# Cross-attention and expert kernel: x2 transposed beside the first shift rows one beat later, front stages moved, W1 loaded in one go, shift rows sent by ScalarE

## The chip, the cores and the metric

One core of a Trainium2 chip runs the whole kernel. The metric is the device time in microseconds of one execution, lower is better. TensorE (PE; PEld for its weight loads), VectorE (DVE), ScalarE (ACT), GpSimd (POOL) and SyncE (SP) run side by side and wait for each other through semaphores. SyncE and ScalarE issue the DMAs.

## The reference

Eight batches of 256 tokens of width 128 pass through cross-attention with 16 heads of 8, and then through a layer of eight experts of which two are chosen per token:

```python
x = x + mha(layernorm(x), ctx, ctx, Wq, bq, Wk, bk, Wv, bv, Wo, bo)   # 16 heads, softmax over 256 keys
n = layernorm(x)
probs = softmax(n @ Wr + br)                 # 8 experts
cw = top-2 of probs, scattered to 8 columns
h = relu(n @ W1[e] + b1[e])                  # 128 -> 256, all e
x = x + sum_e cw[e] * (h @ W2[e] + b2[e])    # 256 -> 128
```

## The kernel before

Each batch (two tiles of 128 tokens) goes through some twenty stages. Time is cut into **beats**: every engine runs a loop over the same beat numbers, and a stage with number k of batch n stands in beat 4n + k (`at(t, beat)`; `during` for stages that last four beats). So the batches follow each other at four beats, and one beat holds parts of up to five batches. The order of work inside a beat is the order of the `if` blocks in an engine's loop; nothing reorders it.

In beat 4n + 0 to 3 TensorE makes the scores once for their row maxima (`maxima`, VectorE reduces them to `negm`). GpSimd splits the negated maxima into two parts, TensorE transposes these (`shift_transposes`, half 0 in beat 4n + 2, half 1 in 4n + 4), ScalarE copies them to `shift_rows` (`take_shift`), and a DMA writes them as further rows of `Qs`, so that the second scores (`SCORES`, beats 4n + 3 to 6) come out with the maximum taken off. ScalarE makes the exponentials `probs`, TensorE multiplies them with `v_pad` (`values`). Heads are transposed and divided (beat 7), then `ctxT`, the output projection and the residual (8), `x2n` (ScalarE, end of 8; for batch 0 in beat 9), `x2_transposes` and `router` (9), the combining weights (GpSimd's `combine_weights` in 9, `weight_transposes` and `store_weights` in 10, from where SyncE broadcasts them through DRAM into `cw_b`), the hidden products (`hidden`, four beats from 11) and the down products (`down`, from 12), then the output (16). `late` and `experts` add one beat from batch `LATE` = 4 on, so beat 27 has no hidden products.

A VectorE gate turns each hidden product into `g_t`, ScalarE copies it to `g_hi`, GpSimd subtracts to `g_lo`, and the down product uses both; each product is three passes of rounded parts. Hidden products and maxima share three PSUM banks in turn (`turn_order`, `turn_taken`): a hidden product waits for the gate or the maximum three uses before.

The **front stages** of batches 4 to 7 (`later`) stand in earlier beats: statistics, `xn`, input transposes (`IN_T`), query/key/value projection (`PROJECT`), taking them on ScalarE and stacking them by DMAs of SyncE (`STACK`). Batches 0 to 3 (`early`) are done in beats 0 to 2 and before. All small transposes and projections share one PSUM bank `misc` (`take_bank` waits for the use before). `load_down` loads W2, `load_hidden` a quarter of W1 in each of beats 4 to 7; both are split in beats 5 to 9 (`weights_high` on ScalarE, `weights_low` on GpSimd).

Of the kernel before, what the change touches and what calls it, by code (L numbers as in the profile page):

```python
# [8 lines left out]
ACT = mybir.ActivationFunctionType  # L9
AX = mybir.AxisListType  # L10

B, S, D = 8, 256, 128
H, DK = 16, 8
E, DF = 8, 256
P = 128
NT = S // P
TILES = E * DF // P
HG = 8
# [8 lines left out]
QUAD = 4  # L27
# [1 line left out]

STATS, NORM, IN_T, PROJECT, STACK, LOAD_CTX, LOAD_X, ADD_BIAS = -10, -9, -7, -6, -5, -10, -13, -6
MAXIMA, SHIFTS, SCORES, VALUES = 0, (2, 4), 3, 4
HEADS, CONTEXT, X2_T, ROUTER, COMBINED = 7, 8, 9, 9, 10
HIDDEN, DOWN, BIAS2, OUT = 11, 12, 14, 16

EARLY = 4

LATE = 4
FIRST_BEAT, LAST_BEAT = 0, BEATS * (B - 1) + OUT + 1  # L40
LAST_MAXIMA = BEATS * (B - 1) + 3
ENDING = BEATS * (B - 1) + HEADS
SPREAD = 4

FIRST_SHIFTS = 2
FIRST_ADDED = EARLY
LOADS_QK_BIAS, LOADS_W2, LOADS_TAIL = 2, 4, 4
FIRST_WEIGHTS = slice(0, 2), slice(2, E)
# [1 line left out]
LAST = B - 1  # L50
PICK_STEPS = 2
SPLITS, SPLIT_HI_FROM, SPLIT_LO_FROM = 4, 5, 6
BIAS_SUM, FOLD_BIAS, LOAD_W1 = range(3, 7), 7, 4
BUSY_IDENT, BUSY_LOADS, BUSY_STACK, BUSY_BEATS = 6, 4, 8, 2


# [20 lines left out]
def before_last(t, beat):  # L77


    b = at(t, beat)  # L80
    return b if b and b.n < B - 1 else None
# [112 lines left out]
def xattn_moe(nc, x, ctx_in, Wq, bq, Wk, bk, Wv, bv, Wo, bo, Wr, br, W1, b1, W2, b2, out):  # L194
    es = ExitStack()
    with es:
# [255 lines left out]
        def _(sp):  # L452
# [30 lines left out]
            def load_small():  # L483
                sp.dma_start(wo[:, :], Wo).then_inc(wtail_loaded, 16)
                sp.dma_start(bo_b[:, 0, :], bo.broadcast_to([P, D])).then_inc(wtail_loaded, 16)
                sp.dma_start(bv_col[:, :], bv.rearrange("o d -> d o")).then_inc(bv_loaded, 16)
                sp.dma_start(br_b[:, 0, :], br.broadcast_to([P, E])).then_inc(wtail_loaded, 16)
                sp.dma_start(wr[:, :], Wr).then_inc(wtail_loaded, 16)

            def load_down():  # L490
                sp.dma_start(w2_in, W2).then_inc(w2_loaded, 16)
# [1 line left out]
                for k in range(2):  # L493
                    sp.dma_start(b2_in[k * E:(k + 1) * E, :], b2).then_inc(w2_loaded, 16)

            def load_hidden(k):
                rows = slice(k * TILES // SPLITS, (k + 1) * TILES // SPLITS)
                sp.dma_start(w1_in[:, rows, :], W1[:, rows, :]).then_inc(w1_loaded, 16)

            def stack(b):  # L500


                if b.n >= QK_BUFS:
                    sp.wait_ge(s_ready, H // 2 * (b.n - QK_BUFS + 1))
                    sp.wait_ge(zero_rows_ready, 1)
                    sp.dma_start(Qs[b.buf][3::4, :, :].bitcast(F32), zero_rows[:, :, :]).then_inc(stacked[b.buf], 16)
                else:
                    sp.wait_ge(q_rows_ready, b.n + 1)
                    sp.wait_ge(k_rows_ready, b.n + 1)
                sp.wait_ge(qk_hi_ready, 2 * b.n)  # L510
                stack_whole(Qs, q_hi, (0, 1), b.buf, b.par)
                stack_whole(Ks, k_hi, (0, 2), b.buf, b.par)
                sp.wait_ge(qk_lo_ready, 2 * b.n)
                stack_whole(Qs, q_lo, (2,), b.buf, b.par)
                stack_whole(Ks, k_lo, (1,), b.buf, b.par)
# [27 lines left out]
            load_down()  # L543
            stack(Batch(1))
            stack(Batch(2))
            for t in beats:
                if t == SCORES + 2:

                    sp.wait_ge(p_ready, HG + 1)
                    stack(Batch(EARLY - 1))  # L550
                if 0 <= t - LOAD_W1 < SPLITS:
                    sp.wait_ge(p_ready, QUAD * (t - SCORES))
                    load_hidden(t - LOAD_W1)
                b = late(t, OUT)
                if b:
                    sp.wait_ge(out_ready, b.n + 2)
                    sp.dma_start(out[:, b.rows(), :], x_all[:, b.rows(), :]).then_inc(stored, 16)
                b = later(t, LOAD_CTX)
                if b:

                    sp.wait_ge(inT_ps, b.n - 1)
                    load_context(b, c_loaded)
                b = later(t, STACK)
                if b:
                    stack(b)
                for half in range(2):
                    b = at(t, SHIFTS[half])
                    if b and b.n >= FIRST_SHIFTS:
                        shift(b, half)
                b = at(t, COMBINED)  # L570
                if b:
                    broadcast_weights(b)
                b = later(t, LOAD_X)
                if b:
                    if b.n > EARLY:
                        sp.wait_ge(stat_ready[0], b.n)
                    load_x(b, x_loaded)
            sp.wait_ge(stored, 16 * B)

# [182 lines left out]
        def _(act):  # L762
# [11 lines left out]

            def take_shift(b, half):
                act.wait_ge(shift_ps[half], b.n + 1)
                act.activation(shift_rows[:, half, :], misc[0:2 * HG, half * S:half * S + S], ACT.Copy).then_inc(shift_ready[half], 1)
                if b.n < FIRST_SHIFTS:
                    g = group_of(b, half)
                    act.wait_ge(shift_ready[half], b.n + 1)  # L780
                    act.dma_start(Qs[b.buf][64 * g + 3:64 * g + 64:16, :, :].bitcast(F32),
                                  shift_rows[:, half, :].bitcast(F32)).then_inc(shifts_in[half], 16)
# [394 lines left out]
        def _(pe):  # L1177
# [10 lines left out]
            def take_bank(*uses):  # L1188
                for before, of in last_use:
                    pe.wait_ge(*taken[before](of))  # L1190
                last_use[:] = uses

            def transpose(dst, src):
                return pe.transpose(dst, src, ident[0:src.shape[0], 0:src.shape[0]])  # L1194

            def shift_transposes(b, half):
                pe.wait_ge(parts_ready[half], b.n + 1)
                for t in range(NT):
                    last = transpose(misc[0:2 * HG, half * S + t * P:half * S + (t + 1) * P],
                                     negm_parts[:, half, t, :, :, :].rearrange("p b a q -> p (b a q)").bitcast(F32))  # L1200
                last.then_inc(shift_ps[half], 1)

# [62 lines left out]
                last.then_inc(v_ps, 1)  # L1265

            def x2_transposes(b):
                take_bank(("x2T", b))
                pe.wait_ge(x2n_ready, NT * b.n + NT)
                for t in range(NT):  # L1270
                    last = transpose(misc[:, t * P:(t + 1) * P], x2n[:, t, :])
                last.then_inc(x2T_ps, 1)
# [196 lines left out]
            for t in beats:  # L1469
# [4 lines left out]
                if v:  # L1474
                    values(v, vq)
                uses = [(name, of) for name, of in (("ctxT", before_last(t, CONTEXT)), ("shift1", at(t, SHIFTS[1])),
                                                    ("cwT", before_last(t, COMBINED)), ("shift0", at(t, SHIFTS[0]))) if of]
                if uses:
                    take_bank(*uses)
                b = at(t, SHIFTS[1])  # L1480
# [2 lines left out]
                b = before_last(t, CONTEXT)  # L1483
                if b:
                    context_transposes(b)
                b = at(t, SHIFTS[0])
                if b:
                    shift_transposes(b, 0)
# [3 lines left out]
                b = late(t, OUT)  # L1492
                if b and t <= ENDING:
                    out_transposes(b)
                b = before_last(t, X2_T)
                if b:
                    x2_transposes(b)
                b = early(t, 1)
                if b:
                    query_key(b)  # L1500
# [86 lines left out]
```

## Time and profile before

| what | us |
|---|---|
| median of 3 runs | 264.89 |
| lowest and highest | 264.34, 266.52 |
| the profiled execution | 266.29 |
| its span, first to last instruction | 264.5 |

The profile is one execution; times inside it count from the span's start, and the execution took 1.8 us more than its span. Busy times of TensorE overlap, since its products are pipelined, and their ends are modelled: a TensorE that shows busy is not one at its peak. Beats are not marked in the trace. Their starts are read off TensorE: beat t starts with the first scores product of its first block (eight products for the maxima and eight for the second scores make one block, two blocks a beat).

### The profile page before, as it was taken

To read this page: it belongs to the slowest core of one execution; us is meant where nothing else is said; L and a number is where in the kernel's file an instruction comes from. 1 tells how busy PE (TensorE), PEld (TensorE's weight loads), DVE (VectorE), ACT (ScalarE), POOL (GpSimd) and SP (SyncE) were. 2 spreads that over 40 slices of the span, in tenths; PEclk is the share of its full clock that TensorE was granted. 3 is DMA by queue.
4 is the path that set the end of the run, shared out by engine and by line. 5 is a ranking of instruction groups with operands and counts; after the bars stand their busy time and mean duration, and the time that the engine had idled before them with its cause. 6 is when DMAs were issued, how large, how long until landed. Compare 5 with 4: busy or idle time off the path is not lost.

```text
span 264.5 us, 6241 instructions
## 1 busy us (share of the span) xinstructions
PE 233.3 (88%) x2188; PEld 181.6 (69%) x2188; DVE 191.0 (72%) x482; ACT 181.8 (69%) x453; POOL 158.9 (60%) x335
## 2 busy tenths in 40 slices
PE   6785886959889999999999999998999999988994
PEld 6663453536567777777777777776767767987993
DVE  7577567654687778777877687888787576786993
ACT  4377366775887879777967797685877687474651
POOL 6677505497367866776667666751776455365351
PEclk9999799895999999999999999999999999999999
DMA  5467117000350043113410441032005002000200
GB/s 176 139 203 228 49 48 227 11 5 20 129 195 5 20 180 128 45 21 133 158 38 1 93 175 62 0 87 103 0 5 160 6 21 74 11 0 25 79 22 20
DMA packets 15679, 20.49 MB, mean 77 GB/s; under 512 B 2640, under 2 KB 12832, under 8 KB 15520
## 3 DMA queue, kind: packets, MB, share of 16 engines
q1 hardware_dynamic: 14704, 19.63, 23.1%
q10 hardware_dynamic: 944, 0.46, 0.6%
q8 instruction: 18, 0.29, 0.5%
q14 instruction: 13, 0.11, 0.1%
HBM read 11.89 MB, written 1.11 MB: 49 GB/s over the span
## 4 chain that ended last, share of the span: by engine, by line
PE 51%; ACT 21%; DVE 12%; issue 6%; POOL 5%; DMA 4%; ACTq 1%; POOLq 0%
PE turn_bank L1324 11%; PE y_bank L1337 9%; PE s_bank L1383 8%; ACT probs L797 7%; PE o_bank L1358 6%; PE misc L1194 5%; DVE negm L997 4%; ACT g_hi L773 4%; DMA Qs<-shift_rows 3%; DVE g_t L1010 3%; ACT x2n L767 3%; PE y_bank L1309 2%; PE o_bank L1337 2%; PE turn_bank L1389 1%; DVE stats L987 1%
## 5 line engine op out<-in xcount | busy, mean ns | idle before, releaser
L997 DVE TENSOR_REDUCE negm<-turn_bank 128x2 f32<-128x512 f32 x128 | 82.5, 687 | 43.6 <-PE turn_bank L1389 43.3
L678 POOL TENSOR_TENSOR g_lo<-g_t,g_hi 128x256 fp32r<-128x256 f32 x104 | 74.5, 745 | 24.4 <-ACT g_hi L773 24.3
L797 ACT ACTIVATE probs<-s_bank 128x512 f32<-128x512 f32 x128 | 68.8, 589 | 12.5 <-PE s_bank L1383 11.2
L773 ACT ACTIVATE g_hi<-g_t 128x256 fp32r<-128x256 f32 x128 | 51.2, 416 | 34.5 <-DVE g_t L1010 33.8
L1010 DVE SCALAR_TENSOR_TENSOR g_t<-turn_bank,b_neg,cw_b 128x256 f32<-128x256 f32 x128 | 56.2, 477 | 9.8 <-PE turn_bank L1324 9.0
L1383 PE MATMUL s_bank<-Qs,Ks 32*128 32x256 f32 x256 | 35.0, 337 | 12.0 <-ACT probs L797 6.3
L1324 PE MATMUL turn_bank<-x2T_hi,w_hi 128*128 128x256 f32 x128 | 41.2, 322 | 4.1 <-DVE g_t L1010 3.6
L1383 PEld LDWEIGHTS s_bank<-Qs,Ks 32*128 32x128 f32 x256 | 21.1, 190 | 27.4 <-ACT probs L797 14.7
L1358 PE MATMUL o_bank<-probs,v_pad 128*32 128x256 f32 x512 | 36.3, 403 | 0.0
L1324 PE MATMUL turn_bank<-x2T_lo,w_hi 128*128 128x256 f32 x128 | 35.8, 279 | 0.0
L1324 PE MATMUL turn_bank<-x2T_hi,w_lo 128*128 128x256 f32 x128 | 35.8, 279 | 0.0
L1389 PE MATMUL turn_bank<-Ks,Qs 32*128 32x256 f32 x256 | 33.5, 325 | 1.2 <-DMA Qs<-q_hi 0.7
L1337 PE MATMUL y_bank<-g_hi,w_lo 128*128 128x256 f32 x112 | 31.8, 284 | 0.7 <-DVE g_lo L1072 0.7
L1337 PE MATMUL y_bank<-g_lo,w_hi 128*128 128x256 f32 x112 | 31.4, 280 | 0.0
L1337 PE MATMUL y_bank<-g_hi,w_hi 128*128 128x256 f32 x112 | 31.4, 280 | 0.0
L1324 PEld LDWEIGHTS turn_bank<-x2T_hi,w_hi 128*128 128x128 f32 x128 | 24.1, 188 | 9.5 <-DVE g_t L1010 6.0
L1324 PEld LDWEIGHTS turn_bank<-x2T_lo,w_hi 128*128 128x128 f32 x128 | 24.2, 189 | 0.0
L1324 PEld LDWEIGHTS turn_bank<-x2T_hi,w_lo 128*128 128x128 f32 x128 | 24.1, 188 | 0.0
L639 POOL CAST negm_parts<-negm 128x16 fp32r<-128x16 f32 x16 | 3.7, 231 | 31.8 <-DVE negm L997 31.8
L1389 PEld LDWEIGHTS turn_bank<-Ks,Qs 32*128 32x128 f32 x256 | 21.2, 190 | 2.2 <-DVE negm L997 1.0
L1337 PEld LDWEIGHTS y_bank<-g_hi,w_lo 128*128 128x128 f32 x112 | 21.0, 188 | 1.2 <-DVE g_lo L1072 0.9
L1358 PEld LDWEIGHTS o_bank<-probs,v_pad 128*32 128x32 f32 x512 | 13.8, 113 | 10.7 <-issue 1.6
(171 smaller groups left out, 420.0 us busy)
## 6 DMA issues: line engine op xcount, KB each, us to landing
cw_b<-cw_scratch SPq DMA_DIRECT2D x6, 768.0 KB, 5.7
cw_b<-cw_scratch SPq DMA_DIRECT2D x10, 256.0 KB, 3.9
Ks<-k_hi SPq DMA_DIRECT2D x16, 128.0 KB, 2.1
Qs<-q_hi SPq DMA_DIRECT2D x14, 128.0 KB, 2.2
x_all<-in_x_dram SPq DMA_DIRECT2D x8, 128.0 KB, 3.2
Ks<-k_lo SPq DMA_DIRECT2D x8, 128.0 KB, 2.1
Qs<-q_lo SPq DMA_DIRECT2D x8, 128.0 KB, 2.1
cw_b<-in_L_ffn_W_dram SPq DMA_DIRECT2D x1, 1024.0 KB
```

The lines of the kernel that those rows point to most:

```text
L678: pool.tensor_tensor(g_lo[:, n % G_BUFS, :], g_t[:, n % G_BUFS, :], g_hi[:, n % G_BUFS, :].bitcast(F32), ALU.subtract).then_inc(g_lo_ready ...
L767: act.activation(dst[:, t, :], x_all[:, NT * b.n + t:NT * b.n + t + 1, :], ACT.Identity, bias=nmr[:, ln, t:t + 1], scale=rstd[:, ln, t:t + ...
L773: act.activation(g_hi[:, n % G_BUFS, :], g_t[:, n % G_BUFS, :], ACT.Copy).then_inc(g_hi_ready, 1)
L797: act.activation(probs[:, h % P_BUFS, :, :], s_bank[h % 2][:, :, :], ACT.Exp, scale=EXP_SCALE).then_inc(p_ready, 1)
L997: dve.tensor_reduce(negm[:, b.par, :, maxima_head(b, h)], scores_bank(b, h), AX.X, ALU.max, negate=True).then_inc(negm_ready, 1)
L1010: dve.scalar_tensor_tensor(g_t[:, n % G_BUFS, :], hidden_bank(b, n), b1_neg[:, n:n + 1], cw_b[:, b.par, e, :], op0=ALU.max, op1=ALU.mult)\
L1194: return pe.transpose(dst, src, ident[0:src.shape[0], 0:src.shape[0]])
L1324: last = pe.matmul(hidden_bank(b, n), w[:, n, :], xT[:, b.par, :], start=k == 0, stop=k == 2)
L1337: last = pe.matmul(y_of(b), w[:, n, :], g[:, n % G_BUFS, :], start=n == 0 and k == 0, stop=n == TILES - 1 and k == 2)
L1358: last = pe.matmul(o_bank[cols, g, :], padded[:, head // 2, 16 * j:16 * j + 32], probs[:, n % P_BUFS, k, :], start=j == 0 and k == 0, stop ...
L1383: last_s = pe.matmul(s_bank[j][:, t, :], Ks[s.buf][rows, quad, t * P:(t + 1) * P], Qs[s.buf][rows, quad, :], start=True, stop=True)
L1389: last_m = pe.matmul(scores_bank(m, k + j)[:, t, :], Qs[m.buf][rows, quad, t * P:(t + 1) * P], Ks[m.buf][rows, quad, :], start=True, stop= ...
```

## The change

Five things change. The x2 transposes, the router, the combining weights, the hidden and down products and the output of batches 0 to 3 come one beat later, and `LATE` becomes 8, so that no batch is put off further: batches 4 to 7 keep their beats for hidden, down and output, while their x2 transposes, router and combining weights come one beat later too. The x2 transposes stand beside the first shift rows in the `misc` bank, whose left half they use; shift rows now always use its right half. The front stages of batches 4 to 7 move: statistics and normalising two beats earlier, input transposes three, projection and stacking two, the context load three. W1 is loaded in one go after stack 2, and x of batch 4 with the small loads. ScalarE issues the shift rows' DMA for all batches, not for the first two alone.

```diff
-STATS, NORM, IN_T, PROJECT, STACK, LOAD_CTX, LOAD_X, ADD_BIAS = -10, -9, -7, -6, -5, -10, -13, -6
+STATS, NORM, IN_T, PROJECT, STACK, LOAD_CTX, LOAD_X, ADD_BIAS = -12, -11, -10, -8, -7, -13, -13, -6
-HEADS, CONTEXT, X2_T, ROUTER, COMBINED = 7, 8, 9, 9, 10
-HIDDEN, DOWN, BIAS2, OUT = 11, 12, 14, 16
+HEADS, CONTEXT, X2_T, ROUTER, COMBINED = 7, 8, 10, 10, 11
+HIDDEN, DOWN, BIAS2, OUT = 12, 13, 15, 17
-LATE = 4
+LATE = 8
-FIRST_SHIFTS = 2
+FIRST_SHIFTS = B
...
                 sp.dma_start(wr[:, :], Wr).then_inc(wtail_loaded, 16)
+                load_x(Batch(EARLY), x_loaded)
...
             stack(Batch(1))
             stack(Batch(2))
+            load_hidden()
...
-                if 0 <= t - LOAD_W1 < SPLITS:
-                    sp.wait_ge(p_ready, QUAD * (t - SCORES))
-                    load_hidden(t - LOAD_W1)
...
-                act.activation(shift_rows[:, half, :], misc[0:2 * HG, half * S:half * S + S], ACT.Copy).then_inc(shift_ready[half], 1)
+                act.activation(shift_rows[:, half, :], misc[0:2 * HG, S:2 * S], ACT.Copy).then_inc(shift_ready[half], 1)
                 if b.n < FIRST_SHIFTS:
...
-                    last = transpose(misc[0:2 * HG, half * S + t * P:half * S + (t + 1) * P],
+                    last = transpose(misc[0:2 * HG, S + t * P:S + (t + 1) * P],
...
             def x2_transposes(b):
-                take_bank(("x2T", b))
+                if b.n == LAST:
+                    take_bank(("x2T", b))
...
-                                                    ("cwT", before_last(t, COMBINED)), ("shift0", at(t, SHIFTS[0]))) if of]
+                                                    ("cwT", before_last(t, COMBINED)), ("shift0", at(t, SHIFTS[0])),
+                                                    ("x2T", before_last(t, X2_T))) if of]
...
+                b = before_last(t, X2_T)
+                if b:
+                    x2_transposes(b)
                 b = at(t, SHIFTS[0])
                 if b:
                     shift_transposes(b, 0)
...
-                b = before_last(t, X2_T)
-                if b:
-                    x2_transposes(b)
```

## Rows read from the trace of the kernel before

**Rows 1.** The page's busy times (share of the span, instructions) of each engine

```profile
PE 233.3 (88%) x2188; PEld 181.6 (69%) x2188; DVE 191.0 (72%) x482; ACT 181.8 (69%) x453; POOL 158.9 (60%) x335
```

**Rows 2.** Windows: start:end length, busy of PE, PEld, DVE, ACT, POOL; PEclk, DMA, GB/s

```profile
29.99:74.18 44.19, 35.37 (x351) 22.15 (x351) 27.38 (x67) 30.51 (x68) 22.95 (x52) 0.87 0.24 77
74.18:101.42 27.24, 25.78 (x261) 20.29 (x260) 20.72 (x55) 21.52 (x56) 19.12 (x40) 1.00 0.24 85
101.42:128.57 27.15, 25.98 (x265) 20.49 (x265) 21.04 (x55) 21.43 (x56) 19.16 (x40) 1.00 0.27 90
128.57:155.73 27.16, 26.02 (x263) 20.51 (x263) 20.40 (x51) 21.44 (x56) 17.99 (x36) 1.00 0.27 81
155.73:179.44 23.71, 22.58 (x240) 17.41 (x239) 18.65 (x47) 17.81 (x45) 16.40 (x33) 1.00 0.27 80
179.44:204.74 25.30, 23.02 (x239) 17.56 (x238) 20.40 (x51) 18.39 (x47) 14.45 (x30) 1.00 0.19 55
204.74:228.76 24.02, 23.16 (x216) 18.24 (x215) 15.91 (x44) 16.95 (x45) 11.50 (x23) 1.00 0.11 30
```

**Rows 3.** The same view, beats 16, 17, 18 and 19

```profile
101.42:108.07 6.65, 6.47 (x67) 4.98 (x66) 6.08 (x16) 4.78 (x13) 4.37 (x9) 1.00 0.50 161
108.07:115.82 7.75, 6.94 (x67) 5.48 (x66) 5.65 (x20) 5.91 (x18) 5.78 (x14) 1.00 0.01 2
115.82:122.79 6.97, 6.97 (x71) 5.64 (x71) 4.97 (x12) 5.22 (x13) 5.87 (x10) 1.00 0.14 35
122.79:128.57 5.78, 5.60 (x63) 4.38 (x63) 4.33 (x8) 5.52 (x14) 3.14 (x9) 1.00 0.49 193
```

**Rows 4.** Timeline of ScalarE, beats 16 to 19: start, length, line, tiles [idle before]

```profile
107.15 1.61 ACT L773 ACTIVATE g_hi<-g_t 128x256 fp32r<-128x256 f32 x4 [1.77 <-DVE g_t L1010]
109.44 1.05 ACT L797 ACTIVATE probs<-s_bank 128x512 f32<-128x512 f32 x2
...
126.00 0.48 ACT L879 ACTIVATE q_whole<-misc,bqk 128x256 f32<-128x256 f32 x1
...
127.51 1.32 ACT L773 ACTIVATE g_hi<-g_t 128x256 fp32r<-128x256 f32 x4
```

**Rows 5.** Timeline of VectorE and TensorE, beat 17

```profile
110.55 0.39 PE L1383 MATMUL s_bank<-Qs,Ks 32*128 32x256 f32 x2 [0.37 <-ACT probs L797]
...
112.57 0.17 DVE L1022 TENSOR_TENSOR logits<-misc,br_b 128x16 f32<-128x16 f32 x1
...
113.95 1.67 DVE L1010 SCALAR_TENSOR_TENSOR g_t<-turn_bank,b_neg,cw_b 128x256 f32<-128x256 f32 x4
```

**Rows 6.** Window of beat 9

```profile
53.90:61.82 7.92, 5.67 (x47) 4.21 (x47) 4.44 (x19) 4.97 (x14) 6.62 (x12) 0.82 0.01 2
```

**Rows 7.** Timeline of GpSimd and ScalarE, beats 8 and 9

```profile
50.13 2.78 POOL L673 TENSOR_TENSOR x_all<-x_all,bo_b 128x256 f32<-128x256 f32 x4 [0.61 <-DVE bo_b L1164]
52.87 2.51 POOL L624 TENSOR_TENSOR w_lo<-cw_b,w_hi 128x512 fp32r<-128x512 f32 x2
...
56.78 0.88 ACT L767 ACTIVATE x2n<-x_all,nmr,rstd 128x128 f32<-128x128 f32 x2 [1.02 <-POOL nmr L605]
```

**Rows 8.** Waits: who waited for whom: us in total, times, longest

```profile
PE s_bank L1383 <- DMA Qs<-shift_rows: 4.4, 4, 2.4
```

**Rows 9.** Timeline of beats 6 to 8: shift rows' issue and what follows it

```profile
40.99 0.54 ACTq L781 DMA_DIRECT2D Qs<-shift_rows  x1
...
41.57 1.08 ACT L797 ACTIVATE probs<-s_bank 128x512 f32<-128x512 f32 x2 [0.62 <-PE s_bank L1383]
...
44.63 0.38 PE L1383 MATMUL s_bank<-Qs,Ks 32*128 32x256 f32 x1 [2.42 <-DMA Qs<-shift_rows]
...
52.02 0.55 ACTq L781 DMA_DIRECT2D Qs<-shift_rows  x1
```

**Rows 10.** Timeline of TensorE, beats 17 and 18: moved blocks

```profile
115.29 0.38 PE L1194 MATMUL misc<-ident,xn 128*128 128x128 f32 x2
...
121.39 0.59 PE L1251 MATMUL misc<-inT,wq_grouped 128*128 128x256 f32 x2
```

More of the change, by code:

```diff
@@ L52 @@
 SPLITS, SPLIT_HI_FROM, SPLIT_LO_FROM = 4, 5, 6
-BIAS_SUM, FOLD_BIAS, LOAD_W1 = range(3, 7), 7, 4
+BIAS_SUM, FOLD_BIAS = range(3, 7), 7
 BUSY_IDENT, BUSY_LOADS, BUSY_STACK, BUSY_BEATS = 6, 4, 8, 2
@@ L494, in load_down, with load_hidden @@
                     sp.dma_start(b2_in[k * E:(k + 1) * E, :], b2).then_inc(w2_loaded, 16)
-            def load_hidden(k):
-                rows = slice(k * TILES // SPLITS, (k + 1) * TILES // SPLITS)
-                sp.dma_start(w1_in[:, rows, :], W1[:, rows, :]).then_inc(w1_loaded, 16)
+            def load_hidden():
+                for k in range(SPLITS):
+                    rows = slice(k * TILES // SPLITS, (k + 1) * TILES // SPLITS)
+                    sp.dma_start(w1_in[:, rows, :], W1[:, rows, :]).then_inc(w1_loaded, 16)
             def stack(b):
@@ L573, in _ @@
                 b = later(t, LOAD_X)
-                if b:
-                    if b.n > EARLY:
-                        sp.wait_ge(stat_ready[0], b.n)
+                if b and b.n > EARLY:
+                    sp.wait_ge(stat_ready[0], b.n)
                     load_x(b, x_loaded)
@@ L1494, in _ @@
                     out_transposes(b)
-                b = before_last(t, X2_T)
-                if b:
-                    x2_transposes(b)
                 b = early(t, 1)
```

## Prediction

> **What bounds the kernel now.** I read the busy shares first, then stretches cut at beats, then, within a beat, the engines' own timelines, and last the list of waits. TensorE is busy 88% of the span [rows 1]; that says it is near the bound, not where it is late. Cut at the beats, the trace shows three full periods of four beats, 27.24, 27.15 and 27.16 us, then 23.71, 25.30 and 24.02 us without front stages, the 23.71 with one beat in which no expert block runs [rows 2]. Below, A, B, C and D are the beats whose number leaves 0, 1, 2 and 3 when divided by four. In a full period they take 6.65, 7.75, 6.97 and 5.78 us [rows 3]. C is solid TensorE work (6.97 of 6.97). B is not: it holds the router, the x2 transposes and the input transposes, and 0.81 us of TensorE idle.
>
> Why B is long can be followed on ScalarE: the four g_hi of beat A, then x2n, then the first exponentials of B start at 109.44, 1.37 us into B [rows 4]. The second block of scores waits for them and starts at 110.55; so VectorE gets its second maxima late, and then runs the router's chain from 112.57 before its gates start at 113.95 [rows 5]. So B is a chain of ScalarE, TensorE and VectorE, while C is a pile of TensorE work.
>
> The start is looser: beats 4 to 11 take 44.19 us with 35.37 busy [rows 2]. Beat 9 alone takes 7.92 us with 5.67 busy [rows 6], since its x2 transposes wait for x2n of batch 0, started at 56.78 on ScalarE after GpSimd worked through four bias adds and a weight split from 50.13 [rows 7]. TensorE waited four times for shift rows, 4.4 us in all, longest 2.4 [rows 8]: that one is beat 7, where ScalarE issued at 40.99 and the scores started at 44.63, in the beats in which, by the code, SyncE sends stack 3 and pieces of W1 [rows 9].
>
> **Part 1, the rebalanced period.** Blocks are priced by the distance between starts. Query/key and value projections: 121.39 to 122.79, 1.40 us. Input transposes: 115.29 to 115.82, 0.53; the router, four small products as well, 0.5 [rows 10, 3]. Scores 0.44, values 1.0, an expert beat's 24 products 2.9, a short copy on ScalarE 0.4 are estimates that fill C, which has no idle TensorE. Times inside a beat count from its start and are worked out by following each engine's order of instructions with these durations. New places: A gets the projections, B gets query/key taking on ScalarE, C gets x2, router and input transposes, D keeps the weight transposes alone.
> - A. Out transposes and their add (0.42 on VectorE) leave for B in the first four batches. ScalarE enters A without xn and yT, so exponentials end near 1.7, scores at 1.9, projection of the context 2.85 to 3.3, experts to 6.2, projections to 7.6. Today 6.65.
> - B. The tail of A on ScalarE (g_hi, yT, x2n) ends near 8.2, now only 0.5 into B. take_values, exponentials to 2.0, scores 2.05, no router in between, gates from 3.9, experts end 5.45. Today 7.75: 2.3 less. But ScalarE still has query/key taking (126.00 to 127.51, 1.5), four g_hi (1.3) [rows 4] and xn (0.9, as x2n in [rows 7]) and is free only at 7.4, 2.0 into C.
> - C. Exponentials 2.0 to 3.1; scores 3.15 (1.2 us of TensorE idle). Then ScalarE copies shift rows 3.0 to 3.4 and now issues their DMA. That is a new wait with its own queue: behind it stand the two x2T copies, the second exponentials and the router's exponentials; TensorE's router waits for the first x2T copy, and everything of TensorE stands behind the router. An issue holds ScalarE: probs started 0.62 us idle after the one at 40.99 [rows 9]. So x2T is ready at 4.4, router 4.45 to 4.9, VectorE's router chain 5.05 to 6.5, experts end 7.85, input transposes 8.4. Today 6.97.
> - D. Exponentials 0.7 late, weight transposes 0.22, store_weights (0.7) before the second exponentials, experts, heads: 5.9. Today 5.78.
>
> Sum 27.35 against 27.15: **+0.2** a period, in effect nothing. TensorE's work is the same (25.98 of 27.15 is busy), so the floor is about 26; bounds for a period are -1.1 (all idle gone) and +1.5 (C also pays the exponentials of an overfull B). I take +0.2, since both late arrivals in C follow from rows.
>
> **Part 2, which beats are full.** Expert blocks start at beat 12, not 11, and beat 27 is full. Front stages of batch 4 fall in beats 4 to 9, all without experts.
> - Beats 12 to 15: no down products in 12, so A is 7.2 and the sum 27.0 against 27.24: -0.2.
> - 16 to 19: +0.2.
> - 20 to 23: nothing of IN_T and NORM is left, so ScalarE is free earlier in C (scores at 2.25, not 3.15) and 0.53 goes: 25.9 against 27.16: **-1.25**.
> - 24 to 27: A 6.25, B 6.45 (no work in A covers the ScalarE tail, so B pays it), C 6.85, D 5.9: 25.4 against 23.71, because beat 27 now has its experts: **+1.7**.
> - 28 to 31: 25.4 against 25.30: +0.1.
> - 32 to 35: 24.6 against 24.02: **+0.6**; router and weights of batch 6 are one beat closer to the ending, whose head transposes then wait for the weight copies (0.4).
>
> Sum from beat 12 to beat 36: 155.8 against 154.6, **+1.2** (bounds -5 and +7 from those of the periods).
>
> **Part 3, the start, to beat 12 at 74.18.** Beats 4 to 11 hold 8.8 us of idle TensorE.
> - W1 in one go after stack 2, about 24.6: it moves out of beats 4 to 7 and beside nothing that waits; its splits come in beats 7 and 8 as before. Shift rows of beat 6 (that is, for beat 7) then share the DMA engines with stack 3 only; the undisturbed price from issue to start of scores is 1.9 (52.02 to 53.90, [rows 9, 6]). But xn of batch 4 now stands in beat 5 ahead of the exponentials of 6 (0.9), so the issue is later: beat 7 starts 0.8 earlier, not 1.7. The Trainium skill (DMA: Bandwidth & Descriptors, Queues, rings and completion order) says that each DMA engine takes turns by packet between SyncE's and ScalarE's queues; then the 3.6 us of beat 6 would not be W1's alone, and beat 7 would start as late as today, 0.8 us later than I take. The row of the wait fits either reading.
> - Beat 7 and 8: input taking and projections of batch 4 come in, 0.9 of xn goes out: beat 9 starts near 54.1, +0.2 in all. The input work fills idle time.
> - Beat 9: no x2 transposes, router or input transposes. It ends when the second exponentials end, after x2n; x2n waits for GpSimd, which is bound by its own work from bo_b on (0.5 earlier): 58.3 against 61.82.
> - Beat 10: ScalarE has query/key of 4 (1.5), then xn of batch 5, for which GpSimd first ends a weight split (2.5) and the root (1.4, from the split's end at 55.38 to x2n at 56.78 [rows 7]): near 61.1. Exponentials to 62.2, scores, issue, x2T, router 63.5, inputs: beat 11 at 65.1 (6.8 against 6.55).
> - Beat 11: no experts, but weight transposes wait for GpSimd (x2 low part, 2.3 us of combining) to 67.8; then scores, copies, exponentials: beat 12 at **70.3**, 3.9 us earlier.
> Bounds: GpSimd's splits and roots can hold beat 12 back to 73.2 (-1); if those waits are shorter than worked, 68.2 (-6). An extra load of x (128 KB) before W2 is hidden: SyncE waits for k_hi before stack 1 anyway. TensorE's clock was 0.82 in beat 9 and 0.87 over beats 4 to 11 [rows 2, 6], after idle stretches; it stays a risk there on both sides.
>
> **Shift rows on ScalarE.** All four waits for shift rows are in beats 5 to 11; from 12 on none shows [rows 8], since experts' 2.93 us cover the 1.9. So SyncE's queue cost nothing there, and ScalarE's 12 further issues of 0.62 give 7.4 us more on ScalarE, of which the five in C beats with a router are on the path (inside the numbers above), those in A are hidden by ScalarE's wait for the gates (1.77 before 107.15 [rows 4]). The Trainium skill (same page, Issuing engines are not separate DMA queues) says that another issuing engine saves only the sequencer's time, usually small beside the transfer; here it is a third of it and on ScalarE it is not free.
>
> **Sum.** Profiled span 264.5 - 3.9 + 1.2 = 261.8. The profiled execution took 266.29, so it would be 263.6; the median of the runs is 264.89, so **262.2** (-1.0%).
>
> **The rivals.**
> 1. Balance pays (faster): B's 2.3 us is real and C's pile is not, because ScalarE enters C earlier than 2.0. Then a period reaches about 26.3: five stretches at -1 more each: 257. For it: B is the only beat with idle TensorE. Against: ScalarE's list in B.
> 2. C is late (slower): ScalarE's backlog from B plus the issue holds x2T. From 1.0 us more per C beat than worked (six of them, 10 to 30), the change loses: 262.2 + 6 = 268. It decides from 0.45 us on. For it: TensorE stands behind one copy. Against: B's end itself moves if ScalarE is late, so not all adds.
> 3. The start doesn't give its 3.9 (no change): GpSimd's queue is the bound, and it doesn't get less work: -1 only: 265.1.
> 4. Shift rows arrive no earlier and x2T is no beat too early: the moved stages only trade places: 264.9; I count it with 3.
>
> **How the numbers follow.** Forecast 0.40 (own range 260.3 to 264), rival 1 0.25, rival 2 0.13, rivals 3 and 4 0.22. Faster by over 1%: rival 1 and somewhat over half of the forecast, 0.47. Within 1%: the rest of it, rivals 3 and 4: 0.40. Slower: rival 2, 0.13. 1% (2.6 us) is about what a measurement of this kernel can tell from no change. Range 257 to 267.5: it takes in rival 1's middle and 3, and leaves out the far half of rival 2.
>
> **What would show it.** Beat 12 (first context work of batch 1 with hidden blocks) near 70.5; B beats of 5.5; C beats over 8 with an idle stretch before the router that ends with x2T's copy; no "x2n" wait of 2.2; span from beat 12 to 36 about 156. The forecast is wrong if C beats are 7.3 or less, or if beat 12 starts after 72.

## The result, and the profile after

The changed kernel takes 269.63 us (median of 4 runs, 267.49 to 270.32), the kernel before 264.79 beside it (264.34 to 266.52): a ratio of 1.0147, 95% interval 1.0099 to 1.0195; the quotient of the two medians is 1.018. Ratios in this text leave out runs over 1.5% above the fastest of their kernel. So it is slower by about 1.5%, where I forecast 262.2, 1% faster, and the range ended at 267.5. The profiled execution took 269.12 with a span of 267.3; the forecast span was 261.8.

The busy times of the page say nothing of it: TensorE is busy 232.1 us, a little less than in [rows 1]. What is new is in the page's row of the granted clock (tenths of full speed in 40 equal slices of the span), which falls in the middle and later, where the kernel before stood at full clock from beat 12 to 36 (1.00 in each of those stretches of [rows 2]):

```profile
PE 232.1 (87%) x2192; PEld 182.2 (68%) x2192; DVE 191.5 (72%) x482; ACT 181.7 (68%) x453; POOL 158.4 (59%) x335
...
PEclk9999599998999799999999999799999999999999
```

The windows of the changed kernel, cut at its own beats (start:end length, busy of PE, PEld, DVE, ACT, POOL, granted clock, DMA share, GB/s), answer to [rows 2]: beats 4 to 11, then the six periods, then beats 12 to 35 as one, then beat 36 to the end.

```profile
30.35:70.54 40.19, 32.53 (x345) 19.64 (x345) 26.07 (x64) 30.38 (x68) 22.82 (x51) 0.91 0.21 66
70.54:98.97 28.43, 25.63 (x248) 20.33 (x248) 20.81 (x54) 20.87 (x54) 18.08 (x39) 0.94 0.27 86
98.97:126.34 27.37, 25.59 (x264) 20.39 (x264) 21.14 (x55) 21.34 (x56) 19.07 (x40) 1.00 0.25 83
126.34:153.09 26.75, 25.07 (x259) 19.99 (x259) 20.50 (x51) 20.27 (x53) 17.85 (x36) 1.00 0.26 82
153.09:180.75 27.66, 25.35 (x251) 20.29 (x250) 20.76 (x51) 18.90 (x48) 15.83 (x33) 0.94 0.15 47
180.75:206.90 26.15, 23.84 (x252) 18.77 (x252) 20.50 (x51) 18.85 (x48) 15.91 (x33) 1.00 0.14 48
206.90:231.62 24.72, 23.17 (x216) 18.26 (x215) 15.39 (x44) 17.14 (x45) 11.68 (x23) 1.00 0.18 60
70.54:231.62 161.08, 148.66 (x1483) 118.03 (x1483) 119.09 (x306) 117.37 (x299) 98.42 (x199) 0.98 0.21 68
231.62:267.30 35.68, 30.00 (x231) 27.64 (x230) 26.18 (x69) 18.07 (x50) 16.07 (x28) 0.98 0.09 32
```

Beat 12 starts at 70.54, as forecast (70.3), 3.64 earlier than before. From beat 36 on nothing changed: 35.68, before 264.5 - 228.76 = 35.7. All the loss lies between: 161.08 against the 154.58 of the kernel before and the 155.8 of my sum. Two of the six periods show 0.94 of clock, and they are the two furthest off the forecast.

The same view by beats: 16 to 19 (A, B, C, D, against [rows 3]), then three more C beats, 14, 22 and 26:

```profile
98.97:106.60 7.63, 7.29 (x73) 5.99 (x72) 6.54 (x19) 5.29 (x14) 3.86 (x9) 1.00 0.39 141
106.60:112.51 5.91, 5.91 (x59) 4.63 (x58) 4.51 (x9) 4.83 (x14) 3.64 (x10) 1.00 0.18 47
112.51:120.44 7.93, 6.48 (x69) 5.12 (x68) 5.75 (x20) 6.17 (x20) 6.15 (x14) 1.00 0.30 101
120.44:126.34 5.90, 5.90 (x66) 4.65 (x66) 4.33 (x8) 5.05 (x13) 5.42 (x10) 1.00 0.06 20
...
83.60:93.06 9.46, 8.02 (x70) 6.65 (x70) 5.88 (x20) 6.20 (x20) 7.67 (x16) 0.82 0.25 85
...
139.88:147.20 7.32, 5.98 (x67) 4.71 (x66) 5.51 (x20) 5.12 (x17) 5.84 (x12) 1.00 0.33 110
166.03:174.86 8.83, 7.49 (x65) 6.23 (x65) 5.76 (x20) 5.14 (x15) 5.46 (x13) 0.81 0.01 2
```

Beat 14 is beat 18 with the same work and the clock at 0.82: 1.53 us longer, and TensorE is busy 1.54 longer. Beat 26 stands to beat 22 the same way, 1.51 longer.

ScalarE's timeline of beat 18, from 0.6 us into it, shows what stands before the router:

```profile
113.12 0.86 ACT L766 ACTIVATE xn<-x_all,nmr,rstd 128x128 f32<-128x128 f32 x2
113.89 1.05 ACT L796 ACTIVATE probs<-s_bank 128x512 f32<-128x512 f32 x2
114.84 0.36 ACT L776 ACTIVATE shift_rows<-misc 16x256 fp32r<-16x256 f32 x1
115.22 0.53 ACTq L780 DMA_DIRECT2D Qs<-shift_rows  x1
115.80 0.38 ACT L821 ACTIVATE x2T<-misc 128x256 f32<-128x256 f32 x1 [0.61 <-ACT shift_rows L776]
116.08 0.38 ACT L822 ACTIVATE x2T_hi<-misc 128x256 fp32r<-128x256 f32 x1
```

From the end of the copy of the shift rows (115.20) to the start of the x2T copy ScalarE does nothing but issue: 0.6 us. TensorE waits, as its timeline of beat 14 shows, where the clock falls soon after:

```profile
87.64 0.58 PE L1280 MATMUL misc<-wr,x2T 128*128 128x8 f32 x4 [1.06 <-ACT x2T_hi L822]
88.28 0.28 PE L1324 MATMUL turn_bank<-x2T_lo,w_hi 128*128 128x256 f32 x1
88.40 0.28 PE L1324 MATMUL turn_bank<-x2T_hi,w_lo 128*128 128x256 f32 x1
...
89.33 0.41 PE L1324 MATMUL turn_bank<-x2T_lo,w_hi 128*128 128x256 f32 x1
89.54 0.41 PE L1324 MATMUL turn_bank<-x2T_hi,w_lo 128*128 128x256 f32 x1
```

The same product starts 0.12 us after the one before it at 88.40 and 0.21 after it at 89.54: 2.4 GHz and then 1.2. Such half-clock stretches between beats 12 and 36, read off the trace's clock: from 88.56 and from 170.48, 3.41 us each, both in C beats; the profile of the kernel before has none there. The waits of TensorE name the cause of the idle time (us in total, times, longest), and that of [rows 8] has shrunk to one:

```profile
PE misc L1280 <- ACT x2T_hi L822: 7.5, 7, 1.3
...
PE s_bank L1383 <- DMA Qs<-shift_rows: 0.8, 1, 0.8
```

The four runs spread over 2.8 us, and the mean clock goes with the time: 0.970 at 267.49, 0.966 at 269.12, 0.958 at 270.15, 0.959 at 270.32. The 23 runs of e1, e2 and e3 below, whose profiles have no such stretch, spread over 1.0 to 1.7 us with mean clocks of 0.973 to 0.987, so the low clock is not an accident of the one execution that was profiled. (The mean clock takes in the start, where the kernel before has half-clock stretches of its own, 0.947 to 0.976 over its runs; so it compares kernels with the same start only.)

### The profile page after: what moved, and what is told of

It reads as the page before. It is cut to its first block, busy times and chain, and to the rows that moved or that the text cites. A ratio compares the mean times of both kernels' runs of the same rounds, so it can differ in the third digit from the quotient of the medians.

```text
span 267.3 us, 6250 instructions
## 1 busy us (share of the span) xinstructions
PE 232.1 (87%) x2192; PEld 182.2 (68%) x2192; DVE 191.5 (72%) x482; ACT 181.7 (68%) x453; POOL 158.4 (59%) x335
## 4 chain that ended last, share of the span: by engine, by line
PE 57%; ACT 18%; DVE 8%; POOL 8%; issue 5%; DMA 2%; ACTq 2%; POOLq 0%; DVEq 0%
PE turn_bank L1324 15%; PE y_bank L1337 13%; PE o_bank L1358 8%; PE s_bank L1383 6%; ACT probs L796 5%; PE misc L1193 5%; ACT g_hi L772 3%; POOL w_lo L623 2%; ACTq L780 2%; DVE negm L996 2%; PE misc L1280 2%; PE o_bank L1337 2%; ACT shift_rows L776 1%; ACT x2n L766 1%; POOL rstd L601 1%
## 5 line engine op out<-in xcount | busy, mean ns | idle before, releaser
L1383 PEld LDWEIGHTS s_bank<-Qs,Ks 32*128 32x128 f32 x256 | 20.9, 188 | 24.6 <-ACT probs L796 15.9
L1324 PE MATMUL turn_bank<-x2T_lo,w_hi 128*128 128x256 f32 x128 | 36.5, 285 | 0.0
L1324 PE MATMUL turn_bank<-x2T_hi,w_lo 128*128 128x256 f32 x128 | 36.4, 285 | 0.0
L1337 PE MATMUL y_bank<-g_hi,w_hi 128*128 128x256 f32 x112 | 32.1, 287 | 0.0
L1337 PE MATMUL y_bank<-g_lo,w_hi 128*128 128x256 f32 x112 | 32.1, 286 | 0.0
L1324 PEld LDWEIGHTS turn_bank<-x2T_hi,w_hi 128*128 128x128 f32 x128 | 24.8, 194 | 3.9 <-DVE g_t L1009 1.1
L1324 PEld LDWEIGHTS turn_bank<-x2T_lo,w_hi 128*128 128x128 f32 x128 | 25.0, 195 | 0.0
L1324 PEld LDWEIGHTS turn_bank<-x2T_hi,w_lo 128*128 128x128 f32 x128 | 24.8, 194 | 0.0
L1337 PEld LDWEIGHTS y_bank<-g_hi,w_lo 128*128 128x128 f32 x112 | 21.8, 194 | 1.0 <-DVE g_lo L1071 0.9
L597 POOL TENSOR_TENSOR neg_mean<-mv,minus_one 128x2 f32<-128x2 f32 x16 | 3.1, 196 | 32.2 <-DVE mv L990 31.2
L1337 PEld LDWEIGHTS y_bank<-g_hi,w_hi 128*128 128x128 f32 x112 | 21.9, 195 | 0.0
```

Of the source, the lines that this page charges most:

```text
L1324: last = pe.matmul(hidden_bank(b, n), w[:, n, :], xT[:, b.par, :], start=k == 0, stop=k == 2)
L1337: last = pe.matmul(y_of(b), w[:, n, :], g[:, n % G_BUFS, :], start=n == 0 and k == 0, stop=n == TILES - 1 and k == 2)
L1383: last_s = pe.matmul(s_bank[j][:, t, :], Ks[s.buf][rows, quad, t * P:(t + 1) * P], Qs[s.buf][rows, quad, :], start=True, stop=True)
```

## The experiments

**e1, the issue back on SyncE** from batch 2 on, all else as changed.

```diff
-FIRST_SHIFTS = B
+FIRST_SHIFTS = 2
```

> The changed kernel, but SyncE issues the shift rows from batch 2 on, as before the change. Theory 1 (ScalarE's issue stands ahead of the x2T copies, TensorE idles 1.06 to 1.34 us before the router in each of the C beats 10, 14, 18, 22, 26 and 30, and after two of these idle stretches its clock is granted at half for 3.4 us, 1.5 us each): the idle before the router falls to 0.45 to 0.75, VectorE's second maxima then bound the router's chain, a C beat is 0.3 to 0.4 shorter, fewer or no stretches of low clock between beats 12 and 36: span 262 to 264, ratio to before 0.99 to 1.00. Rival A (the pile of transposes, router and VectorE's chain in C costs by itself, and the low clock is chance): C beats 7.9 and two low stretches stay, ratio 1.01 to 1.015. Rival B (SyncE is late with the shift rows in the new order): waits for shift rows appear at the start of D beats, ratio above 1.015.

262.47 us, ratio to before 0.9919 [0.989, 0.9948]. One constant turns 1.5% slower into 0.8% faster. The clock stands at 1.00 from beat 12 to 36, and the C beats are shorter: beats 14 and 18, then 22, then beats 12 to 35 as one; TensorE's wait for x2T_hi falls from 7.5 to 3.1 us.

```profile
83.81:91.35 7.54, 6.75 (x70) 5.18 (x69) 5.66 (x20) 6.03 (x20) 6.14 (x14) 1.00 0.32 108
110.77:118.28 7.51, 6.75 (x71) 5.18 (x70) 5.62 (x20) 6.03 (x20) 6.15 (x13) 1.00 0.32 107
137.72:144.32 6.60, 6.00 (x68) 4.74 (x68) 5.39 (x20) 4.95 (x17) 5.79 (x12) 1.00 0.36 122
...
70.76:225.81 155.05, 146.18 (x1484) 115.16 (x1483) 118.18 (x306) 115.79 (x299) 98.08 (x198) 1.00 0.21 70
```

```profile
PE misc L1280 <- ACT x2T_hi L822: 3.1, 7, 0.6
```

So a C beat pays 0.42 us directly with input work (7.93 against 7.51) and 0.72 without (7.32 against 6.60), and the clock's loss is gone with the idle time: 161.08 - 155.05 = 6.0 us, of which 3.04 is the clock in beats 14 and 26 and 3.0 the direct price (2 x 0.42 + 3 x 0.72).

**e2, the x2T copies first**, the issue still on ScalarE but behind them.

```diff
+                b = before_last(t, X2_T)
+                if b:
+                    act.wait_ge(shift_ps[0], min(b.n + 3, B))
+                    take_x2(b)
                 b = at(t, SHIFTS[0])
                 if b:
                     take_shift(b, 0)
...
-                b = before_last(t, X2_T)
-                if b:
-                    take_x2(b)
```

> The changed kernel, but ScalarE copies x2T and x2T_hi ahead of the first shift rows and their DMA. Theory 1: the router waits for both x2T copies and the shift copy, no longer for the issue: idle before it 0.45 to 0.75, C beats 0.3 to 0.4 shorter, fewer stretches of low clock; the shift rows leave 0.7 later, which the expert products hide, but in beat 10 (no experts) D starts later by 0.3: ratio 0.99 to 1.00. Rival A: as the changed kernel, 1.01 to 1.015.

262.18 us, ratio 0.9916 [0.9884, 0.9948]; beat 18 and beats 12 to 35:

```profile
110.96:118.46 7.50, 6.78 (x69) 5.18 (x68) 5.63 (x20) 6.16 (x20) 6.15 (x13) 1.00 0.32 107
...
70.92:226.04 155.12, 146.41 (x1484) 115.22 (x1483) 118.17 (x306) 116.82 (x299) 97.77 (x197) 1.00 0.20 70
```

The added wait is for the transposes of the shift rows in the same bank. As good as e1, with every issue still on ScalarE. It is the place in the order that costs, not the engine.

**e3, TensorE kept busy.** As changed, with four products of the identity into a free bank ahead of the router in C beats; the wait for x2T stays.

```diff
+                    if t > HIDDEN:
+                        h, hq = experts(t, HIDDEN)
+                        turn_taken(("hidden", TILES * h.n + QUAD * hq))
+                        keep_busy(hidden_bank(h, QUAD * hq)[:, 0:P], FILL)
                     router(b)
```

> The changed kernel with four dummy 128x128 products (about 0.9 us of TensorE) in the PSUM bank of the first hidden product, between the second scores and the router, in each C beat from 14 on: the stall stays and only its idleness goes. Theory 1: C beats without low clock are as long as they are (7.9 and 7.3), the low stretches at beats 14 and 26 vanish: span 267.3 - 3.0 = 264.3, and the runs scatter less; ratio 0.995 to 1.005. Rival A (low clock is chance or comes from elsewhere): low stretches stay, and the filler only adds: 1.015 to 1.025.

266.13 us (265.75 to 267.08 in 10 runs), ratio 1.0052 [1.0025, 1.0079]. Beats 14 and 26, then beats 12 to 35:

```profile
83.32:91.28 7.96, 7.58 (x78) 6.11 (x78) 5.77 (x20) 6.18 (x20) 6.18 (x14) 1.00 0.30 101
164.23:171.56 7.33, 7.08 (x75) 5.69 (x75) 5.52 (x20) 4.83 (x15) 4.10 (x9) 1.00 0.01 4
...
70.24:228.82 158.58, 151.87 (x1531) 120.77 (x1531) 118.75 (x306) 117.32 (x299) 98.41 (x199) 1.00 0.21 69
```

The lengths 7.96 and 7.33 are those that beats 18 and 22 of the changed kernel have at full clock, so the x2T wait is paid in full; only the clock stays up. That separates the two prices: by the medians 269.63 - 266.13 = 3.5 us for the clock and 266.13 - 262.47 = 3.7 for the wait, by the ratios 2.5 and 3.5. In the profiles it is 161.08 - 158.58 = 2.5 and 158.58 - 155.05 = 3.5. The dummy products are not free everywhere: beat 34, where TensorE waits only 0.3 us for x2T, grows with beat 35 by 0.5 us. With that put right the profiles give 3.0 for the clock and 3.0 for the wait, as above.

**e10, the cost doubled.** The first shift rows of batches 3 and up go in two half-sized DMAs, with the same bytes.

```diff
+                    parts = 2 if b.n >= TWICE and half == 0 else 1
+                    for k in range(parts):
+                        act.dma_start(...).then_inc(shifts_in[half], 16)   # part k of the rows
```

> The changed kernel, but from batch 3 on ScalarE sends the first shift rows in two DMAs of half the rows: the suspected cost doubled, in the C beats 14, 18, 22, 26 and 30. Theory 1: the idle before the router grows by 0.5 to 0.6 us, to 1.6 to 1.9; a C beat without low clock goes to 8.4 to 8.5 and 7.8 to 7.9 (5 x 0.55 = 2.8 us in all), and as many or more stretches of half clock follow (two to four, 1.5 us each): span 270 to 273, ratio 1.025 to 1.035. Rival A (the issue is not on the path): C beats as they are, ratio 1.01 to 1.02.

274.99 us (273.6 to 279.75; the profile below is of the slowest), ratio 1.0371 [1.0322, 1.0421]. Beats 14 and 22; ScalarE's issues of beat 14; TensorE's wait:

```profile
83.07:94.88 11.81, 9.53 (x71) 8.15 (x70) 5.98 (x20) 6.49 (x20) 8.79 (x18) 0.71 0.20 69
145.28:153.36 8.08, 5.98 (x66) 4.71 (x66) 5.51 (x20) 5.12 (x17) 5.86 (x12) 1.00 0.30 100
```

```profile
85.79 1.36 ACTq L783 DMA_DIRECT2D Qs<-shift_rows  x2
87.20 0.38 ACT L825 ACTIVATE x2T<-misc 128x256 f32<-128x256 f32 x1 [1.44 <-issue]
```

```profile
PE misc L1284 <- ACT x2T_hi L826: 11.4, 7, 2.1
```

Two issues hold ScalarE 1.44 us where one held it 0.61. TensorE idles 1.9 to 2.1 us before the router, and the clock halves in four of the five C beats 14 to 30 (6.83 us in three of them, 3.41 in the fourth); beat 22, the fifth, is 8.08 at full clock, 0.76 above the 7.32 of the changed kernel (0.55 was expected). The count of stretches holds for the profiled execution alone, at a mean clock of 0.934; the other five had 0.954 to 0.959 and took 3 to 6 us less, so they must have had fewer. That the price grows with the wait does not hang on it: the ratio of 1.037 is that of the other five.

**e4, the issue alone.** The kernel before, with ScalarE sending all shift rows.

```diff
-FIRST_SHIFTS = 2
+FIRST_SHIFTS = B
```

> The kernel before with one part of the change: ScalarE issues the shift rows of all batches (12 more issues of about 0.6 us on it). Theory 1: no product waits for what stands behind the issue in the old order (x2T is copied in the beat between), so nothing changes: ratio 0.998 to 1.004. Rival B (the issue on ScalarE costs wherever it stands): 12 issues of 0.6, a part of them on the path: 1.01 to 1.02. If the old shift rows were late from SyncE: below 0.995.

265.25 us, ratio 1.0005 [0.9978, 1.0032]; beats 12 to 35 take 154.99 us, before 154.58:

```profile
74.04:229.03 154.99, 146.59 (x1476) 114.53 (x1475) 116.68 (x303) 117.34 (x302) 99.16 (x199) 1.00 0.22 71
```

With the x2 stages in B the same issue costs at most 0.4 us in all: no TensorE work waited for what stood behind it. The loss needs both parts of the change together.

**e5, the router later.** As changed, but from beat 13 on the router stands behind the first hidden and down products.

```diff
-                b = before_last(t, ROUTER)
-                if b:
-                    router(b)
+                if t < HIDDEN and before_last(t, ROUTER):
+                    router(before_last(t, ROUTER))
...
+                    if t > HIDDEN and k == 0 and before_last(t, ROUTER):
+                        router(before_last(t, ROUTER))
```

> The changed kernel, but from beat 13 on TensorE runs the router behind the first pair of hidden and down products of its beat instead of ahead of it. ScalarE still issues ahead of the x2T copies. Theory 1, as far as the clock goes: the idle of 1.1 to 1.3 us is split by 0.8 us of products, so no stretch of half clock comes from it: span 263.5 to 264.5. The router still starts when x2T is there, and VectorE's chain and gates follow it, so the fourth hidden product waits as long: C beats 7.6 to 7.9 against 7.9, ratio 0.995 to 1.002. Rival A2 (TensorE's own queue is the bound, VectorE is not): each C beat gives back the whole 0.8, ratio 0.98 to 0.985.

266.21 us, ratio 1.0048 [1.0008, 1.0088]. Beat 18, beats 12 to 35, and a new wait:

```profile
110.18:118.09 7.91, 6.93 (x70) 5.22 (x70) 5.72 (x20) 6.18 (x20) 6.19 (x13) 1.00 0.30 102
...
69.78:227.94 158.16, 148.04 (x1483) 115.59 (x1483) 118.69 (x307) 117.30 (x299) 98.55 (x199) 1.00 0.21 69
```

```profile
PE turn_bank L1324 <- DVE g_t L1009: 3.4, 7, 0.8
```

C is as long as before the edit (7.93), and the clock stays up. The one idle stretch is split: a short wait for x2T_hi (0.16 us in beat 18, 0.45 without input work), and 0.43 where a hidden product waits for a gate. In both kernels the router starts 4.05 us into beat 18 and VectorE's router chain 4.67, so the gates behind that chain come no earlier, and the hidden products that ran ahead wait for them. Like e3 this keeps the clock and not the time: what stands ahead of the router passes its delay on to TensorE through VectorE too.

**e8, everything together:** e2's order from batch 1 on, ScalarE sending batches 0 to 2 and SyncE the rest, e5's router. **e11** is the same with the router in its old place.

```diff
-FIRST_SHIFTS = B
+FIRST_SHIFTS = 3
...
+                if b and b.n:
+                    act.wait_ge(shift_ps[0], min(b.n + 3, B))
+                    take_x2(b)
...
```

> A version from the runs so far: the changed kernel with x2T copied first from batch 1 on, shift rows issued by ScalarE for batches 0 to 2 and by SyncE after, and the router behind the first pair of products. Theory 1: C beats 7.2 to 7.4 and 6.3 to 6.5 (now 7.5 and 6.6 with either fix alone), beats 10 and 11 together 12.1 as in the changed kernel: span 259.5 to 260.5, ratio 0.983 to 0.989. Rival A2: C beats 6.9 and 6.2: ratio 0.978 to 0.982. If VectorE's chain bounds C alone: as with one fix, 0.989 to 0.992.

> The best of the fixes without the late router: x2T copied first from batch 1 on, shift rows issued by ScalarE for batches 0 to 2 and by SyncE after. C beats 7.5 and 6.6, which VectorE's chain bounds, as with either fix; beats 10 and 11 together 12.1 as in the changed kernel, against 12.9 and 13.1 with one fix; beat 34 6.1: span 260.6, ratio 0.987 to 0.991. If C were bound by the wait for x2T still: 0.980 to 0.985.

e8: 263.10 us, ratio 0.992 [0.9885, 0.9956]. e11: 263.51, 0.9939 [0.9912, 0.9966]. Beat 18 of e8, then of e11, which are the beat of e1 and e2 again:

```profile
109.82:117.34 7.52, 6.72 (x69) 5.18 (x69) 5.65 (x20) 6.03 (x20) 6.13 (x13) 1.00 0.32 107
```

```profile
109.89:117.39 7.50, 6.77 (x69) 5.17 (x69) 5.62 (x20) 6.03 (x20) 6.16 (x13) 1.00 0.32 107
```

Both gain less than expected (0.983 to 0.989 and 0.987 to 0.991). With the issue out of the way four orders of TensorE and ScalarE (e1, e2, e8, e11) give the same 7.5 us, which points at VectorE: in e1 it goes from its second maxima to the router's chain without a pause, where it waited 0.31 us for the router in the changed kernel. e9 tests that.

**e9, VectorE's order.** e8, with the first gate of a C beat ahead of the router's chain.

```diff
                         gate(h, n)
+                        if t > HIDDEN and n == QUAD * q and before_last(t, ROUTER):
+                            top_two(before_last(t, ROUTER))
+                            rank(before_last(t, ROUTER))
+                            choose(before_last(t, ROUTER))
```

> The version before this one, and VectorE runs the first gate of a C beat ahead of the router's chain. The fourth hidden product waits for that gate, so by theory 1 (VectorE's chain of 1.4 us ahead of the gates bounds C) the wait before it goes: C beats 6.8 to 7.1 and 6.0 to 6.2, ratio 0.975 to 0.983. If TensorE's queue was the bound already: no change against the version before. If the later combining weights hold up D (weight transposes): D beats over 6.2, and a part is given back.

263.44 us, ratio 0.9936 [0.9905, 0.9968]. Beats 18 and 19:

```profile
110.73:117.78 7.05, 6.52 (x70) 5.15 (x70) 5.36 (x20) 5.49 (x19) 5.51 (x10) 1.00 0.34 114
117.78:124.12 6.34, 5.96 (x67) 4.65 (x67) 4.57 (x9) 5.50 (x14) 5.98 (x13) 1.00 0.09 26
```

C gives 0.47 us against e8 and D takes 0.44 (6.34 against the 5.90 of the changed kernel). That confirms VectorE's order as what sets a C beat with input work, and it is no gain; the expected 0.975 to 0.983 was missed. The C beats without input work hardly move (6.57 for beat 22 against 6.63 in e8, where 6.0 to 6.2 was expected): TensorE's wait for a gate only moves to the end of the beat, 0.57 us.

**e7 and e12, the W1 part.** e7 is the kernel before with W1 in one go and x of batch 4 with the small loads. e12 is e1 with both put back.

```diff
             stack(Batch(2))
+            for k in range(SPLITS):
+                load_hidden(k)
             for t in beats:
-                if 0 <= t - LOAD_W1 < SPLITS:
-                    sp.wait_ge(p_ready, QUAD * (t - SCORES))
-                    load_hidden(t - LOAD_W1)
...
+                load_x(Batch(EARLY), x_loaded)
```

> The kernel before with one part of the change: W1 in one go after stack 2, and x of batch 4 with the small loads. Forecast as in the prediction: the shift rows of beat 6 land without W1 beside them, 1.9 to 2.5 us from issue to scores instead of 3.6, beat 7 starts 1.1 to 1.7 earlier; beat 9 ends with GpSimd's chain, which gives back a part: beat 12 is 0.5 to 1.5 earlier, ratio 0.994 to 0.998. Rival C (packets take turns, so W1 was not in the way): beat 7 starts as before, ratio 0.999 to 1.002. A time above 1.003 would mean that W1 in one go is in somebody's way earlier.

> The version with SyncE's issue from batch 2 on, with W1 loaded in beats 4 to 7 and x of batch 4 in beat 3 as in the kernel before: what W1 in one go is worth in the new order. As in the prediction: beat 7 starts 1 to 1.7 later, of which the rest of the start (GpSimd's splits and roots up to beat 11) hides a part: beat 12 0.3 to 1.2 later, ratio 0.993 to 0.998. If W1 in one go brought the whole of the earlier start: beat 12 2 to 4 later, ratio 1.00 or above. If nothing: 0.992.

e7: 264.39 us, ratio 0.9976 [0.994, 1.0012]: inconclusive. Its beat 6, then beats 4 to 11:

```profile
38.52:43.00 4.48, 3.32 (x43) 1.82 (x44) 3.33 (x10) 3.86 (x9) 2.88 (x4) 1.00 0.44 138
...
29.26:72.00 42.74, 34.57 (x350) 21.17 (x350) 27.20 (x67) 30.45 (x68) 23.88 (x53) 0.89 0.20 68
```

Beat 6 falls from the 5.92 of the kernel before to 4.48, and beat 7 starts 1.64 us earlier, as expected. The wait of 2.42 us for the shift rows [rows 8, 9] is 0.98 us here, so 1.4 of it was W1's. e12: 263.51 us, ratio 0.9948 [0.9917, 0.9979]; its beat 6 and beats 4 to 11:

```profile
38.64:44.97 6.33, 3.90 (x48) 2.23 (x48) 3.52 (x9) 5.57 (x12) 2.88 (x4) 1.00 0.53 168
...
29.29:70.50 41.21, 33.61 (x345) 20.47 (x345) 26.22 (x63) 30.56 (x68) 23.37 (x51) 0.88 0.24 79
```

In the new order W1's pieces still lengthen beat 6, and beat 7 starts at 44.97 against 44.12 in e1, but beat 12 starts at 70.50 against 70.76. Where beats 7 to 11 make up for it was not tested; the prediction named GpSimd's splits and roots. The forecast for e12, beat 12 later by 0.3 to 1.2, was missed. So in the new order the moved stages alone bring the 3.6 us gained by beat 12, with W1 in pieces as well. Beat 12 starts between 69.78 and 70.92 in all profiles of the new order, so a difference of some tenths there says nothing.

## Why the prediction was wrong

**The step that failed** is the C beat of Part 1 and its place in the sum. I saw the wait (router behind x2T behind the issue), placed it rightly, and priced it as idle time alone. As idle time the price was right: five issues of 0.62 are 3.1 us, and e1 gives back 3.0 beside the clock. The granted clock stood in the prediction as a risk of the start only, and from beat 12 on it was put at nothing; none of the signs named beforehand was about it. The price that decided was the clock: 3.04 us in the profiled execution, 2.5 to 3.5 by e3. I had read from [rows 1] that TensorE is near the bound, and that should have warned me: a kernel that runs on TensorE's products loses most when these take 0.21 us instead of 0.12.

Rival 2 had the place and the sign, with a chance of 0.13, but not the price. It wanted ScalarE's backlog to hold x2T by 1.0 us more per C beat; in fact C beats at full clock were shorter than I had worked with input work (7.93 against 8.4) and 0.47 longer without (7.32 against 6.85). The rest came through the clock. Its 268 is still the nearest of the forecasts to 269.63.

**Point by point.**
- Beat 12 at 70.3: right, 70.54. But half of its working isn't, so the hit is in part luck: beat 9 was 3.95 us (54.48 to 58.43), close to the 4.2 forecast, beat 10 was 7.39 instead of 6.8, beat 11 4.72 instead of 5.2, and W1's 0.8 us counts for nothing there (e12).
- Beats 16 to 19: 27.37 for 27.35, with errors that cancel: A 7.63 for 7.6, B 5.91 for 5.45, C 7.93 for 8.4, D 5.90 for 5.9. B's 0.46 was missed since I followed ScalarE and VectorE there and not TensorE, which shows busy for all 5.91. So B gained 1.84 over [rows 3], not 2.3. The B beats 25 and 29 came out at 6.63 for 6.45.
- C without front stages, at full clock: 7.32 for 6.85 (6.95 in beat 22). The router's bank is shared, and the router waits for both x2T copies, not the first alone: the waits name `x2T_hi`, and TensorE idles 1.34 us. The second copy starts 0.28 us behind the first. The other part is that ScalarE waits 0.47 us for the transposes of the shift rows there, which I hadn't worked: it copies them 0.11 us behind the start of the second scores (142.01 and 141.90 in beat 22), and 0.15 ahead of it in beat 18.
- Periods: 28.43, 27.37, 26.75, 27.66, 26.15, 24.72 for 27.0, 27.35, 25.9, 25.4, 25.4, 24.6. Of the 5.3 us too many in all, 3.04 are the clock's and 1.3 those of the three C beats without input work; the two with it took 0.9 less than worked (2 x 0.47), and the other beats 1.9 more, of which B beats have 1.7.
- Beats 32 to 35 and the end: right (24.72 for 24.6, 35.68 for 35.7).
- Shift rows on ScalarE: said to be hidden in A and on the path in C, which is right. e4 shows it free in the old order, e1 and e2 that it is the whole of the loss in the new one. The sentence of the Trainium skill (DMA: Bandwidth & Descriptors, Issuing engines are not separate DMA queues) that another issuing engine saves only the sequencer's time, usually small beside the transfer, is about what is saved. What is spent here is 0.61 us of ScalarE in each C beat, and the runs price it at 6 us (by the ratios) to 7 us (by the medians) in all.
- From that page's other rule (Queues, rings and completion order), turns by packet, I had worked that beat 7 would start as late as before without W1's pieces. That working was wrong, for beat 7 came 1.64 us earlier in e7; the rule itself is not tested by it.
- Rival 1, that balance pays, did not come, with the issue removed either: beats 12 to 35 take 155.05 in e1, the 154.58 of before and half a microsecond. Rival 3 fell with beat 12.

Without the issue ahead of x2T the kernel reaches the forecast's number: spans of 261.5 (e1), 261.8 (e2) and 260.7 (e11) against 261.8, medians of 262.47 and 262.18 against 262.2. That is luck. The forecast had the issue's 3.1 us in it, so without them it would have said 258.7, and e1 lies 2.8 above that, by the B and C beats and a start of beat 12 that came 0.4 later than worked. The best version found is e2, 0.9916 [0.9884, 0.9948], not to be told from e1; it beats both kernels.

**Open.** Which C beats lose the clock: in the profile two of the five from 14 to 30, with the same idle time (1.06 or 1.34 us) in all of them. The runs show that the loss comes with the idle time (before the router: none of the five C beats after 0.6 us or less in e1 and e2, two after 1.06 to 1.34, four after 1.9 to 2.1 in the slowest execution of e10), not what picks the beat. Each count is from one profiled execution. What e7's 1.64 us at beat 7 become by beat 12 (72.00 against 74.18) could not be told from the spread in the time of the whole.

## What to carry to other kernels

When a change puts a DMA issue on an engine, look at the next instruction behind it and ask who waits for that; moving the issue behind two short copies was worth 2.3% here (0.9916 against 1.0147), and it was free elsewhere. Price an idle stretch of TensorE in a solid TensorE stage twice, once as time and once as clock, and try filling it with dummy products to part the two. When a stage gets shorter on the engines that were late, sum up the work of the engine that was not: it is the new floor (B here, 5.91 us of busy TensorE).

## What the runs showed of the hardware that was not expected

- An idle stretch of 1.06 to 1.34 us before the router was followed in two of five C beats by 3.41 us at 1.2 GHz, worth 1.5 us each; 1.9 to 2.1 us of idle time, in the slowest execution of e10, by 6.83 us of it in three of five. The Trainium skill (TensorE: Matmul & The Clock Gate, A second HAM failure mode: psum-queue depth-cycling) tells of short idles between groups of products, frequent enough to make the clock swing; here one gap of 1.34 us was enough in beat 26, which has no other of 0.3 us or more (beat 14 has 0.38 before its second scores and then the 1.06), and in e1, with 0.6 us or less before the router, none was followed by it.
- Four dummy products in that gap kept the clock up in all five C beats (e3), though the beats were as long.
- Two DMAs of half the rows in a row hold ScalarE 1.44 us, 0.83 more than one of all the rows; an issue's price does not go by its bytes.
